# All steps of an eight-core RG-LRU and routed-attention kernel in another order, the head's loads by the time of their need

### What is the reference?

```python
# x: 16 x 1024 x 256, f32
def rg_lru(x):
    u = x @ Wi.T + bi
    g = sigmoid(x @ Wg.T + bg)
    h[t] = g[t] * h[t-1] + (1 - g[t]) * u[t]          # scan over 1024 tokens
    return h @ Wo.T + bo

def routed_attention(x):                               # 8 experts, D = 128
    logits = normalize(x) @ normalize(sim) - sigmoid(gates)
    m = logits > 0                                     # the top 2 where none is active
    w = softmax(where(m, relu(logits), -1e9))
    q, k, v = (einsum('tc,ecd,te->td', x, proj, m) for proj in (q_proj, k_proj, v_proj))
    attn = softmax(causal(q @ k.T / sqrt(128)))
    return einsum('td,edc,te->tc', attn @ v, o_proj, m * w)

x = layernorm(x + rg_lru(x))
y = layernorm(x + routed_attention(x))
```

### Which lines change?

The lines of the step string are put in another order; no step is added or removed, and no function is changed. The issuing queue takes its loads in the order of the string as well. Before, `load_x 1` stands behind `load_qkv 1 1`; after, `load_x 0` and `load_x 1` stand ahead of `load_qkv 0 0`, and `load_x 3` ahead of `load_qkv 2 1`. The middle of the diff is left out here; steps are interleaved anew there in the same manner.

```diff
...
-w_prep 1 | load_w 1 | x_split 0 0 | x_split 0 1 | keep_warm 0 | w_prep 0 | bo_split | x_load 0 | load_w 0 | gate 0 0 |
-    scan_in 0 0 | biases | tanh 0 0 | x_split 1 0 | gate 0 1 | scan 0 0 | tanh 0 1 | scan_in 0 1 | load_bo | x_split 1 1 |
-    scan 0 1 | inp 0 0 | load_bias | x_load 1 | h_split 0 0 | load_x 0 | w_prep 2 | h_split 0 1 | inp 0 1 | gate 1 0 |
-    scan_in 1 0 | inp 1 0 | sim_square | tanh 1 0 | x_split 2 0 | load_w 2 | x1_add 0 0 | gate 1 1 | x_split 2 1 | x1_sum 0 0 |
-    ln 0 | sim_sum | tanh 1 1 | w_high 0 0 | scan_in 1 1 | scan 1 0 | ln_apply 0 | inp 1 1 | load_sim | load_gates | w_low 0 0 |
-    gates_tanh | gate 2 0 | sim_norm 0 | x1_turn 0 0 | x1_turn 0 1 | sim_norm 1 | tanh 2 0 | inp 2 0 | scan 1 1 | x_load 2 |
-    sim_norm 2 | scan_in 2 0 | sim_norm 3 | norm_root 0 | gate 2 1 | sim_norm 4 | load_qkv 0 0 | h_split 1 0 | load_qkv 1 0 |
-    load_qkv 2 0 | x_load 3 | logits 0 | load_qkv 0 1 | h_split 1 1 | route_mask 0 | x1_add 1 0 | x1_sum 1 0 | mask_turn 0 |
-    tanh 2 1 | x_split 3 0 | w_high 1 0 | keep_warm 1 | w_low 1 0 | mask 0 0 | ln 1 | w_low 2 0 | spread 0 | mask 0 1 |
-    w_high 2 0 | spread 1 | inp 2 1 | load_qkv 1 1 | spread 2 | load_x 1 | scan_in 2 1
-qkv 0 0 1
-qkv 0 0 0 | x_split 3 1 | ln_apply 1 | spread 3
-qkv 0 1 0 | w_high 0 1 | mask 0 2 | inp 3 0 | w_high 1 1 | scan 2 0 | x1_turn 1 0 | x1_turn 1 1
-qkv 0 0 2
-qkv 0 1 1
-qkv 0 2 1
-qkv 0 2 0 | scan 2 1 | gate 3 0 | load_o | load_qkv 2 1 | logits 1 | mask 0 3
-qkv 0 3 1
-qkv 0 1 2 | x1_sum 2 0 | h_split 2 0 | w_low 0 1 | h_split 2 1 | norm_root 1 | x1_sum 2 1 | mask 0 4
-qkv 0 2 2 | tanh 3 0 | route_mask 1 | x1_add 2 0
-qkv 0 3 2 | load_x 2 | x1_add 2 1
-qkv 0 3 0
-qkv 0 4 0 | mask_turn 1 | gate 3 1
-qkv 0 5 0 | mask 0 5 | w_low 1 1
-qkv 0 4 1
-qkv 0 5 1 | w_low 2 1 | ln 2
-qkv 0 5 2 | inp 3 1 | mask_load 1 0
-qkv 0 6 1 | scan_in 3 0 | mask 0 6
-qkv 0 6 2 | mask_load 1 1 | ln_apply 2 | route_max 0
+x_split 0 0 | keep_warm 0 | gate 0 0 | w_prep 1 | x_load 0 | load_w 1 | gate 0 1 | load_w 0 | inp 0 0 | x_split 0 1 | w_prep 0 |
+    load_bo | biases | bo_split | tanh 0 0 | x_split 1 0 | scan_in 0 0 | inp 0 1 | scan 0 0 | tanh 0 1 | x_split 1 1 |
+    scan_in 0 1 | h_split 0 0 | scan 0 1 | w_prep 2 | h_split 0 1 | gate 1 0 | tanh 1 0 | x_split 2 0 | inp 1 0 | sim_square |
+    x_split 2 1 | scan_in 1 0 | x1_add 0 0 | gate 1 1 | x1_sum 0 0 | ln 0 | sim_sum | load_bias | scan_in 1 1 | scan 1 0 |
+    tanh 1 1 | ln_apply 0 | x_load 1 | w_low 0 0 | w_high 0 0 | inp 1 1 | sim_norm 0 | keep_warm 1 | x1_turn 0 0 | sim_norm 1 |
+    scan 1 1 | sim_norm 2 | x1_turn 0 1 | inp 2 0 | load_w 2 | load_gates | sim_norm 3 | gate 2 0 | gates_tanh | logits 0 |
+    h_split 1 0 | gate 2 1 | sim_norm 4 | norm_root 0 | h_split 1 1 | x1_sum 1 0 | load_sim | route_mask 0 | w_high 1 0 |
+    tanh 2 0 | w_low 1 0 | x_load 2 | mask_turn 0 | tanh 2 1 | x1_add 1 0 | spread 0 | mask 0 0 | spread 1 | load_x 0 |
+    spread 2 | mask 0 1 | ln 1 | spread 3 | scan_in 2 0 | inp 2 1
+qkv 0 0 1
+qkv 0 0 0 | mask 0 2 | x_split 3 0 | ln_apply 1 | load_x 1 | load_qkv 0 0 | w_high 2 0 | scan_in 2 1 | mask 0 3 | x_split 3 1 |
+    w_low 2 0
+qkv 0 1 1 | load_qkv 1 0
+qkv 0 1 0 | x1_turn 1 0 | x1_turn 1 1
+qkv 0 2 1 | inp 3 0 | scan 2 0 | gate 3 0 | load_qkv 2 0
+qkv 0 3 1 | scan 2 1 | w_high 0 1 | h_split 2 0 | norm_root 1
+qkv 0 0 2 | x_load 3 | load_qkv 0 1
+qkv 0 2 0
+qkv 0 1 2 | h_split 2 1 | load_qkv 1 1 | load_o | w_low 0 1 | logits 1 | x1_sum 2 0 | load_x 2 | load_x 3 | load_qkv 2 1 |
+    mask 0 4 | route_mask 1 | gate 3 1 | x1_sum 2 1
+qkv 0 2 2 | x1_add 2 0
+qkv 0 3 0 | x1_add 2 1 | mask_turn 1 | w_high 1 1
+qkv 0 3 2
+qkv 0 4 0
+qkv 0 5 0
+qkv 0 6 0 | inp 3 1
+qkv 0 4 1 | mask 0 5
+qkv 0 5 1 | ln 2 | tanh 3 0
+qkv 0 6 1 | mask 0 6
+qkv 0 5 2
+qkv 0 6 2 | w_high 2 1 | mask_load 1 0 | scan_in 3 0 | w_low 1 1 | w_low 2 1 | ln_apply 2 | mask 0 7
+qkv 0 7 2 | mask_load 1 1 | w_high 3 0
...
-qkv 5 2 2 | o_proj 1 3 1 | score 1 6 | exp 1 6 | weigh 3 | score 1 7 | tile_end 1 2 | p_turn 1 5 1
-qkv 5 3 2 | pv_tile 4 | p_turn 1 6 0 | o_proj 1 3 2 | p_turn 1 6 1 | o_proj 1 3 3
-qkv 5 4 2 | v_turn 4 | tile_end 1 3 | exp 1 7
-qkv 5 5 2
-qkv 5 6 2 | o_proj 1 4 1
-qkv 5 7 2 | qkv_out 4 2 | o_proj 1 4 3 | pv_tile 5 | p_turn 1 7 0 | p_turn 1 7 1 | o_proj 1 4 0 | weigh 4 | fin 1 0 4 |
-    o_proj 1 6 1 | o_proj 1 6 3 | tile_end 1 5 | o_proj 1 6 0 | o_proj 1 6 2 | o_proj 1 7 1 | o_proj 1 7 3 | o_proj 1 7 0 |
-    tile_end 1 6 | o_proj 1 7 2 | tile_end 1 7 | fin 1 4 1 | fin 1 5 1 | fin 1 6 1 | fin 1 7 1
+qkv 5 1 2 | p_turn 1 5 1 | o_proj 1 3 1 | score 1 6 | exp 1 6 | score 1 7
+qkv 5 2 2 | p_turn 1 6 0 | pv_tile 4 | o_proj 1 3 2 | p_turn 1 6 1 | o_proj 1 3 3
+qkv 5 3 2 | exp 1 7
+qkv 5 4 2 | tile_end 1 2
+qkv 5 5 2 | o_proj 1 4 1 | qkv_out 4 2
+qkv 5 6 2 | v_turn 4
+qkv 5 7 2 | weigh 4 | tile_end 1 3 | o_proj 1 4 3 | p_turn 1 7 0 | pv_tile 5 | p_turn 1 7 1 | o_proj 1 4 0 | fin 1 0 4 |
+    o_proj 1 6 1 | tile_end 1 5 | o_proj 1 6 3 | o_proj 1 6 0 | o_proj 1 6 2 | o_proj 1 7 1 | o_proj 1 7 3 | o_proj 1 7 0 |
+    tile_end 1 6 | o_proj 1 7 2 | fin 1 4 1 | tile_end 1 7 | fin 1 5 1 | fin 1 6 1 | fin 1 7 1
```

More of the change, by code:

```diff
@@ L96 @@
+qkv 0 2 2 | x1_add 2 0
[6 more added lines that the diff above has]
+qkv 0 5 1 | ln 2 | tanh 3 0
 qkv 0 4 2
-qkv 0 5 2 | inp 3 1 | mask_load 1 0
-qkv 0 6 1 | scan_in 3 0 | mask 0 6
-qkv 0 6 2 | mask_load 1 1 | ln_apply 2 | route_max 0
-qkv 0 6 0
+qkv 0 6 1 | mask 0 6
+qkv 0 5 2
 qkv 0 7 0
+qkv 0 6 2 | w_high 2 1 | mask_load 1 0 | scan_in 3 0 | w_low 1 1 | w_low 2 1 | ln_apply 2 | mask 0 7
 qkv 0 7 1
-qkv 0 7 2 | mask_load 1 2 | w_high 2 1
+qkv 0 7 2 | mask_load 1 1 | w_high 3 0
@@ L104 @@
 qkv 1 0 1
[L105 to L126, removed]
-qkv 1 7 2
[L128 to L134, removed]
-qkv 2 2 0
-qkv 2 3 0 | exp 0 2 | exp 0 3 | mask 2 3
@@ L137 @@
[L137 to L149, removed]
@@ L150 @@
-qkv 2 4 2
[L151 to L160, removed]
-qkv 3 4 0
-qkv 3 5 0 | x1_turn 4 0 | qkv_out 1 2 | score 0 6 | v_turn 1 | exp 0 6 | o_proj 0 1 3
@@ L163 @@
[L163 to L169, removed]
-qkv 3 6 1
-qkv 3 7 0 | p_turn 0 7 1 | o_proj 0 2 2 | o_proj 0 2 3 | mask_turn 4
-qkv 3 7 1 | qkv_out 2 0 | o_proj 0 3 0 | o_proj 0 3 1 | weigh 1 | o_proj 0 3 2 | route_soft 3
-qkv 3 2 2 | tile_end 0 2 | qkv_out 2 1 | mask_load 4 0 | mask_load 4 1 | o_proj 0 3 3 | pv 1 | score 1 0 | exp 1 0 | exp 1 1
@@ L174 @@
[L174 to L182, removed]
-qkv 4 2 0
-qkv 4 3 0 | o_proj 0 5 2 | o_proj 0 5 3
-qkv 4 1 1 | o_proj 0 6 0 | mask 4 6
@@ L186 @@
[L186 to L194, removed]
+qkv 1 0 2
+qkv 1 0 0 | route_max 0 | mask_load 1 2 | x_load 4
+qkv 1 1 1
+qkv 1 1 0 | x1_turn 2 0
+qkv 1 2 0
+qkv 1 2 1
+qkv 1 3 0 | mask 1 0 | tanh 3 1 | mask 1 1
+qkv 1 1 2 | scan 3 0 | logits 2 | w_high 3 1
@@ new lines @@
+qkv 1 3 1 | mask 1 2 | norm_root 2 | mask 1 3
+qkv 1 4 1 | mask 1 4 | scan_in 3 1 | route_soft 0
+qkv 1 2 2 | scan 3 1 | mask 1 5 | route_mask 2
+qkv 1 3 2 | mask_load 1 3 | mask 1 6
+qkv 1 4 2
+qkv 1 5 1 | mask_turn 2 | mask 1 7
+qkv 1 4 0 | route_max 1 | h_split 3 0 | h_split 3 1
+qkv 1 5 0 | w_low 3 0 | route_max 2 | qkv_out 0 0 | x1_add 3 0
+qkv 1 6 0 | mask_load 2 0
+qkv 1 7 0 | qkv_out 0 1
+qkv 1 6 1 | mask 2 0
+qkv 1 7 1 | x1_sum 3 0 | mask 2 1
+qkv 1 5 2 | x1_add 3 1 | exp 0 0
+qkv 1 6 2 | x1_sum 3 1 | score 0 0 | mask_load 2 1 | mask 2 2 | score 0 1 | ln 3
@@ new lines @@
+qkv 1 7 2
+qkv 2 0 0 | qkv_out 0 2 | x_split 4 0 | exp 0 1 | mask 2 3 | x1_turn 2 1 | mask_load 2 2
+qkv 2 0 1
+qkv 2 1 0 | ln_apply 3
+qkv 2 2 0
+qkv 2 0 2 | w_low 3 1 | mask_load 2 3
+qkv 2 1 2 | p_turn 0 0 0 | p_turn 0 1 0 | score 0 2 | x1_turn 3 0
+qkv 2 3 0 | mask 2 4
+qkv 2 2 2 | score 0 3
+qkv 2 3 2 | exp 0 2
+qkv 2 1 1
+qkv 2 2 1 | v_turn 0 | mask 2 5 | x_split 4 1 | x1_turn 3 1 | route_soft 1
+qkv 2 3 1
+qkv 2 4 0 | p_turn 0 2 0 | weigh 0
+qkv 2 4 1 | exp 0 3
+qkv 2 5 1 | norm_root 3 | mask 2 6 | logits 3 | mask 2 7 | p_turn 0 3 0 | route_mask 3
@@ new lines @@
+qkv 2 5 0
+qkv 2 6 1 | pv 0
+qkv 2 6 0 | load_x 4 | route_max 3
+qkv 2 7 0 | mask_turn 3 | o_proj 0 0 0 | tanh 4 0 | inp 4 0 | gate 4 0 | o_proj 0 0 1 | scan_in 4 0 | scan 4 0
+qkv 2 7 1 | qkv_out 1 0 | mask 3 0 | gate 4 1 | mask_load 3 0 | mask_load 3 1 | o_proj 0 0 2 | o_proj 0 0 3 | qkv_out 1 1 |
+    o_proj 0 1 0 | mask 3 1
+qkv 2 4 2
+qkv 3 0 0 | tanh 4 1 | mask 3 2
+qkv 2 5 2 | score 0 4 | inp 4 1 | mask_load 3 2 | mask 3 3 | scan_in 4 1
+qkv 3 0 1 | mask 3 4
+qkv 3 1 0 | scan 4 1 | h_split 4 0 | route_soft 2 | exp 0 4 | h_split 4 1 | p_turn 0 4 0 | score 0 5 | x1_add 4 0 | exp 0 5
@@ new lines @@
+qkv 2 6 2 | mask_load 3 3
+qkv 3 1 1 | x1_sum 4 0 | x1_sum 4 1 | p_turn 0 4 1 | x1_add 4 1 | ln 4 | o_proj 0 1 1 | o_proj 0 1 2
+qkv 2 7 2 | p_turn 0 5 0 | ln_apply 4
+qkv 3 2 0 | x1_turn 4 0
+qkv 3 2 1 | score 0 6 | mask 3 5 | tile_end 0 0 | p_turn 0 5 1 | exp 0 6 | mask 3 6
+qkv 3 3 1 | qkv_out 1 2
+qkv 3 3 0 | p_turn 0 6 0
+qkv 3 4 0
+qkv 3 4 1 | o_proj 0 1 3 | score 0 7 | route_soft 3
+qkv 3 0 2 | mask 3 7 | v_turn 1 | logits 4
```

(67 more changed lines are left out.)

### What did one profiled run look like?

The page is one execution under the profiler, slowest core; times in us unless marked ns, Lnnn a source line. Parts: engine busy times, 40 slices in busy tenths (PEclk is TensorE's granted clock), DMA queues, the critical chain, the costliest instruction groups (busy, mean ns, idle before and its releaser), DMA issues.

```text
span 265.3 us, 4747 instructions; the slowest of 8 cores (259.0 to 265.3 us)
## 1 busy us (share of the span) xinstructions
PE 247.2 (93%) x1657; PEld 159.6 (60%) x1657; DVE 205.5 (77%) x478; ACT 113.5 (43%) x247; POOL 68.0 (26%) x111
## 2 busy tenths in 40 slices
PE   8697499999999999999999999999999999999880
PEld 3585268888978445555464454456576777767530
DVE  3679589989899897749879698769998545866884
ACT  2777256402404160145223514333433465747842
POOL 5244040021000130002101212404233525126455
PEclk9999869999999999999999999999999999999995
DMA  5899940004355025352002464411160020737402
GB/s 89 203 253 192 262 153 4 0 20 82 101 135 144 2 49 113 59 151 86 4 0 49 99 96 96 103 57 53 34 78 19 2 79 0 117 74 104 88 0 79
DMA packets 45149, 22.11 MB, mean 83 GB/s; under 512 B 29252, under 2 KB 42822, under 8 KB 45126
## 3 DMA queue, kind: packets, MB, share of 16 engines
q1 hardware_dynamic: 45126, 21.81, 36.2%
HBM read 12.86 MB, written 2.13 MB: 56 GB/s over the span
## 4 chain that ended last, share of the span: by engine, by line
PE 79%; SPq 7%; DMA 6%; POOL 3%; DVE 2%; issue 1%; ACT 1%; POOLq 0%; DVEq 0%; ACTq 0%
PE banks L666 78%; DMA x<-x 4%; SPq L571 3%; SPq L557 2%; DMA v<-vs 2%; POOL side L1442 2%; PE banks L716 1%; POOL rs L1452 1%; PE banks L769 1%; SPq L561 1%; SPq L582 0%; PE banks L802 0%; DVE st L1148 0%; ACT tmp L1019 0%; DVE x L1145 0%
## 5 line engine op out<-in xcount | busy, mean ns | idle before, releaser
L666 PE MATMUL banks<-xm,wqkv 128*128 128x256 f16 (+1 forms) x864 | 134.2, 309 | 0.0
L666 PEld LDWEIGHTS banks<-xm,wqkv 128*128 128x128 f16 x864 | 83.1, 98 | 43.6 <-issue 1.0
L1442 POOL TENSOR_TENSOR side<-side,tmp 128x256 f32<-128x256 f32 x48 | 37.9, 790 | 112.7 <-ACT tmp L1019 109.8
L666 PE MATMUL banks<-wo_e,a 128*128 128x512 f16 x192 | 48.2, 379 | 0.1
L1287 DVE TENSOR_TENSOR xm<-x1t,mk 128x2048 f16<-128x2048 f16 (+1 forms) x40 | 40.7, 1022 | 0.6 <-DMA mk<-mask_rows 0.6
L1352 DVE SCALAR_TENSOR_TENSOR x<-banks,cw,x 128x256 f32<-128x256 f32 x64 | 30.9, 482 | 9.1 <-PE banks L666 7.4
L666 PEld LDWEIGHTS banks<-wo_e,a 128*128 128x128 f16 x192 | 18.2, 98 | 17.5 <-issue 1.6
L1019 ACT ACTIVATE tmp<-banks,cw 128x256 f32<-128x256 f32 x48 | 20.7, 470 | 13.8 <-issue 13.6
L666 PE MATMUL banks<-xh,wr 128*128 128x512 f32 (+1 forms) x80 | 23.5, 383 | 3.0 <-DVE xl L1099 1.8
L969 ACT ACTIVATE p<-banks,negmax 128x128 f32<-128x128 f32 (+7 forms) x16 | 11.8, 741 | 28.2 <-DVE negmax L1304 22.7
L1422 POOL TENSOR_TENSOR vp<-mv,epsilons 128x4 f32<-128x4 f32 (+1 forms) x5 | 2.5, 505 | 69.4 <-DVE mv L1159 69.4
(11 more groups left out here) (151 smaller groups left out, 295.8 us busy)
## 6 DMA issues: line engine op xcount, KB each, us to landing
mk<-mask_rows SPq DMA_DIRECT2D x12, 256.0 KB, 6.1
x<-x SPq DMA_DIRECT2D x3, 512.0 KB, 8.3
y<-x SPq DMA_DIRECT2D x3, 512.0 KB, 3.0
xm<-q_proj SPq DMA_DIRECT2D x2, 512.0 KB, 10.0
xm<-k_proj SPq DMA_DIRECT2D x2, 512.0 KB, 11.0
pt<-v_proj SPq DMA_DIRECT2D x2, 512.0 KB, 9.3
x_late<-xt SPq DMA_DIRECT2D x4, 256.0 KB, 5.7
pt<-o_proj SPq DMA_DIRECT2D x1, 1024.0 KB, 9.1
```

The source lines that it names most:

```text
L666: r = pe.matmul(dst, lhsT=w, rhs=m, start=first and n == 0, stop=last and n == len(pairs) - 1)
L1442: pool.tensor_tensor(side[:, j % 2, :], side[:, j % 2, :], tmp[:, n % TMP_RING, :], ALU.add).then_inc(sem("side_added"), 1)
```

### How long did it take before?

| | |
|---|---|
| median of 3 runs | 268.86 us (268.38 to 269.06) |
| the profiled execution's own time | 267.07 us |
| its span on the slowest core (5) | 265.3 us |
| spans of the 8 cores | 259.0 to 265.3 us |
| TensorE busy | 247.2 us (93%) |
| VectorE busy | 205.5 us (77%) |
| ScalarE busy | 113.5 us (43%) |
| GpSimd busy | 68.0 us (26%) |
| share of the chain of waits: TensorE, issuing queue, transfers | 79%, 7%, 6% |

### Did it help?

New time over old: 0.9741, so faster.

| | before | after |
|---|---|---|
| median of 4 runs, us | 268.96 (268.38 to 269.40) | 262.05 (261.63 to 262.85) |
| ratio | | 0.9741, 95% interval 0.9708 to 0.9774 |
| the profiled execution's own time, us | 267.07 | 262.85 |
| spans of the 8 cores in it, us | 259.0 to 265.3 | 257.5 to 261.1 |
| TensorE busy on the slowest core, us | 247.2 | 247.6 |

The kernel is 6.9 us faster. The engines are as busy as before; waiting has gone. The cores have also come closer together: 3.6 us from the fastest to the slowest instead of 6.3.

What follows compares the result with a forecast made beforehand. TensorE hardly pauses from about 37 to 243 us, so time was expected to hang on its standstills in head and tail: 268.9 - 6 - 0.7 + 1.5 = 263.7 us, range 261.0 to 267.2.

Steps and rivals of the forecast that it cites:

- the head: At mask_turn 0: load_x 1 issued earlier and x1_add 1 0 put behind the mask save about 6 us.
- the tail: At v_turn 4: qkv_out 4 2 ahead of tile_end 1 3 saves TensorE at most 0.9 us, 0.7 in the sum.
- new pause: Near 52 us: TensorE waits in qkv 0 4 1 for the later w_low 1 1, costing 1 to 2 us.
- stall plus clock: In the head: TensorE's wait for maskt and its reduced clock behind it, together about 6 us of the slowest core.

Runs made afterwards that it cites:

- the first experiments: The first four follow-up runs, made on one chip; the kernel before took 267.79 us beside them.

### Why the time fell and where the forecast was right or wrong

The forecast was 263.7 us (268.9 less 6 for the head, less 0.7 for the tail, plus 1.5 for a new pause); 262.05 us was measured.

**The mechanism of the head was right.** The main cause is one load: the 256 KB of x for the second chunk were issued behind five of the six halves of the expert weights, and on core 5 the add that needs them could start only at 31.03 us. VectorE had come to that add and, in its fixed order, could not hand out the routing mask behind it; TensorE, which needs the mask for the experts, stood still for 2.8 to 3.9 us on six of the eight cores. With this load alone moved to the front the kernel took 263.18 us against 267.79. With only the add moved behind the mask it took 263.93 us. In the changed kernel with only that load put back, 3.5 us of the gain remained. That VectorE keeps its order shows in the copy of the mask, 0.20 us long. The matmul that turns the mask (L759) had written its input by 28.5 us, and the copy ran at 32.42 us, right behind the add and its statistics. Kernel before, core 5:

```profile
28.29 0.23 PE L759 MATMUL banks<-identb,maskb 128*128 128x128 bf16 x1 [0.51 <-DVE maskb L1237]
...
31.75 0.75 DVE L1148 BATCH_NORM_STATS2 st<-x 128x6 f32<-128x256 f32 x2
32.42 0.20 DVE L1245 CAST maskt<-banks 32x128 f16<-32x128 bf16 x1
...
83.02 0.22 PE L802 MATMUL banks<-causal,identb 128*128 128x128 bf16 x1
```

The Trainium skill, "TensorE: Matmul & The Clock Gate", Architectural detail, says that the queue of VectorE is strictly first in, first out, and the trace agrees.

**The head was sized about right, in part by luck.** About 6 us were read as the price of stall and clock from core 7 (259.0 us), which escaped the stall, against core 5 (265.3 us). The new head with the old middle and tail brought 6.2 us. But the 6.3 us between the two cores are made of three things. Core 7, kernel before:

```profile
26.90 0.23 PE L759 MATMUL banks<-identb,maskb 128*128 128x128 bf16 x1 [0.51 <-DVE maskb L1237]
...
28.38 0.61 PE L769 MATMUL banks<-maskt,xm 32*128 32x128 f16 x8 [0.39 <-DVE maskt L1245]
...
76.72 0.22 PE L802 MATMUL banks<-causal,identb 128*128 128x128 bf16 x1
```

Core 7 was already 1.4 us ahead before the stall (26.90 against 28.29 us). From there to the spread matmuls, which hand the mask on to the experts, core 5 took 2.9 us longer (4.38 against 1.48). From these to the first causal matmul (L802, in the first tile of scores) it took 2.0 us longer (50.35 against 48.34). Only the last two, 4.9 us, are stall and clock, and the load moved alone brought 4.6 us. The rest of the head's 6.2 us came with other moves, which the forecast gave no price. The full change brought 6.9 us, by its interval 6.1 to 7.9. Its effect on the metric, the slowest of eight cores, is to cut off the late end of a spread: beside the first experiments the slowest core of an execution of the kernel before ended at 266.0 us in the median and the fastest at 259.2; for the changed kernel, on another chip, these are 260.3 and 258.1.

**The clock has a price, as the forecast had it.** The forecast put "stall plus clock" together. The clock did fall: on core 5 granted 0.50 (1.2 GHz) from 32 to 36 us behind the pause, and 1.00 after the change. The Trainium skill, "TensorE: Matmul & The Clock Gate", Part 1: The HAM clock gate, says that the array's clock is set by how busy it has been of late; the trace agrees with 0.50 behind the pause. What it costs can be read where cores walk the same steps, in us from the start of the spread matmuls:

| | clock from 28 to 40 us | to the first causal matmul | to the last |
|---|---|---|---|
| kernel before, core 7 | 1.00 | 48.34 | 201.34 |
| kernel before, the six stalled cores | down to 0.50 | 50.35 to 51.08 | 203.36 to 204.08 |
| only the load moved, five cores | 1.00 | 48.32 to 48.36 | 201.33 to 201.51 |
| only the load moved, cores 2, 4 and 5 | lowered | 49.84 to 49.86 | 202.86 to 203.07 |

So it costs 2.0 to 2.7 us where the stall was long, and 1.5 us in the run with the load moved, and little or nothing of it comes back. Where a wait for VectorE follows at once it can vanish: in the changed kernel with the load put back, one core lost 1.7 us to the clock and had 0.2 us of it left at the first causal matmul, while another lost 2.5 us and kept 1.5. Two runs tried to take the clock's effect away by filling the pause with dummy matmuls, and neither was faster: 267.71 us against 267.79 with 12 more of them (the clock still fell on the slowest core), 267.96 us against 268.05 with 18 more. The second held the clock at 1.00 on all cores, but it also made most cores start the spread matmuls 0.6 to 3.5 us after their mask was there and brought later waits, so it is no measure of the clock's price. VectorE stood still as long as before in it: 1.11 us busy of 4 from 28 to 32 us on core 6, against 1.14 on core 5 of the kernel before.

**The new pause near 52 us did not come.** The step of the sum that failed outright is the 1 to 2 us that TensorE was to wait in `qkv 0 4 1` for the split of weights `w_low 1 1`; 1.5 of the 1.65 us by which the forecast was off are this term. The forecast counted 21.5 us of VectorE's work against 20.9 us of TensorE's up to there. On core 4 the split ends at 52.30 us and the matmuls start at 52.74 us, straight behind a projection: 20.7 against 21.1 us from the first expert matmuls. Two sums of some twenty terms, 0.6 us apart, cannot tell a pause from none, and 1.5 us was more than even their difference. TensorE is busy 20.00 of 20 us from 40 to 60 us.

**The tail was put too high.** Up to 0.9 us was expected, and 0.7 taken, because the step that prepares v (`qkv_out 4 2`) now stands ahead of a step of VectorE (`tile_end 1 3`). The slowest core still waits 0.82 us there, after 0.93 before; core 5 no longer waits. Three of the eight cores wait there before and three after. On the slowest core the transpose is issued at 239.22 us, as soon as VectorE has written v, and TensorE resumes at 243.62, 4.4 us later; before, on core 5, it was 4.2 us (243.62 to 247.80). Even before the change VectorE began this step 0.3 us after ScalarE had delivered its part of v (243.17 against 242.86 us), so its place in the order could save little; what TensorE waits for is the transpose on its way. The new head with the old middle and tail took 0.9778 of the kernel before, against 0.9741 for the full change, with overlapping intervals; no share of the later moves can be shown.

**What stays open.** The load alone explains 4.6 of the 6.2 us of the new head. Two things were seen that fit the other 1.6 us, and no run separates them. In the profile of the run with only the load moved, the slowest core is one of three whose clock still fell, which cost 1.5 us; with the new head it fell on none of the eight. And with the new head the mask's copy no longer stands behind the add and its statistics: from the matmul that turns the mask to the spread matmuls it is 0.9 us instead of 1.5. Why the clock fell on those three cores behind waits of 0.4 to 0.6 us, and not on the other five, is not shown.

### What carries over to other kernels?

Where engines walk a fixed order, look for a step that waits for a transfer and has short steps behind it that another engine needs; either move the transfer forward past bulk loads that are needed later, or put the short step first. When the metric is the slowest of several cores, read all cores of one execution: one that escapes a wait helps to price it, but first take off by how much it was ahead before the wait (here 1.4 of 6.3 us). To price a reduced clock, compare the time between two landmarks on cores that walk the same steps with and without it (here 1.5 to 2.7 us); a run that fills the pause changes the start of the other cores as well.

### What did the runs show of the hardware?

The same load in the same program ended VectorE's wait at very different times on the eight cores of one execution. Timeline of the kernel before, core 7:

```profile
26.74 0.68 DVE L1145 TENSOR_TENSOR x<-banks,x 128x512 f32<-128x512 f32 x1
```

On core 7 the data were there in time; the queue had come to the issue of this load at 16.97 us, on core 5 at 20.42. On core 5 the same add started at 31.03 us, and on all but core 7 the add started between 28.18 and 31.30 us. So cores of one program are more than 4 us apart at this step while their DMA engines are nearly full (share 0.87 to 1.05 from 28 to 32 us on cores 0 to 6); other executions have other cores in front. What sets them apart is not shown.

TensorE's clock fell to its lower level (granted 0.50) behind pauses of 2.8 to 3.9 us on six cores, and for a shorter time behind one of 1.8 us on core 6. With the load alone moved, it fell on three of eight cores behind waits of only 0.4 to 0.6 us, all eight having the same steps and nearly the same waits.
